# Column sums of weight tiles: one strided reduce on VectorE per quarter, in place of a four-step tree and of one-column matmuls

### What is the reference?

```python
xn = _layernorm(x, axis=-1)                       # x is [2, 8192, 4096]
# block mask of 32x32 blocks: a block is kept if any of its mask entries is nonzero
w_masked = weight * elem_mask                     # [4096, 4096]
s = einsum('bsk,nk->bsn', xn, w_masked)
# base linear layer with a mixture of 4 active LoRA experts of rank 8
y = einsum('bth,oh->bto', xn, W_base) + b_base
z = einsum('bth,erh->bter', xn, A)                # A, Bm: active experts
contribs = einsum('bter,eor->bteo', z, Bm) * 2.0
alpha = softmax(log(prior + 1e-12) + logits, axis=-1)
g = silu(y + einsum('bteo,bte->bto', contribs, alpha))
x = x + s * g
```

### What was edited?

The tree of three or four adds becomes one `tensor_reduce` over a strided view of the quarter (128 sums of 8 elements that lie 128 apart), and for quarters 1 to 3 one add onto the accumulator. Base tiles 4 to 6 and masked tiles 1 to 3 no longer get their sums by 32 one-column matmuls: VectorE reduces them too, and `wsum` closes them with two one-column matmuls each. Base tiles 0 to 3 and masked tile 0 keep theirs. In the start phase the wait for the constants moves behind the first wave, the order of the products and statistics of token tile 1 changes, and the broadcasts of token tile 1 move some products later. VectorE's order in the start phase and in output tiles 1 to 6 is changed to match.

```diff
--- before.py
+++ after.py
@@ -332,13 +332,13 @@
     def s_idx(i, t):
         return 4 * i + t
 
-    FIRST_SPLIT = NE + NU
+    FIRST_SPLIT = NU + 1
 
     def sum_y(i):
-        return i if i < NE else FIRST_SPLIT + NE - NU + 2 * (i - NE)
+        return i if i < NU else 2 * NU + 2 * (i - NU)
 
     def sum_s(i):
-        return NE + i if i < NE else FIRST_SPLIT + NE - NU + 1 + 2 * (i - NE)
+        return NU + i if i < NU else 2 * NU + 1 + 2 * (i - NU)
 
     def early_tile(i):
         o = 3 * NK * TB + (8 + 8 * (i - NU)) * TB
@@ -469,12 +469,10 @@
                     base_part(n, 0, q, 4 * q + p)
                 for i in range(n + 1):
                     base_part(i, 0, q, 4 * q + n)
-                if q == 0 and n == 0:
-                    eng.wait_ge(init_c, 16)
-                for i in range(NU):
-                    if n == 3:
-                        tile_sum(misc[:, 256 + i:257 + i], y_tile(i), 8 * q, 8 * q + 8,
-                                 opens=i == 0)
+            if q == 0:
+                eng.wait_ge(init_c, 16)
+            for i in range(NU):
+                tile_sum(misc[:, 256 + i:257 + i], y_tile(i), 8 * q, 8 * q + 8, opens=i == 0)
 
         def base_rest(i):
 
@@ -673,40 +671,33 @@
         eng.wait_ge(ws_d, NU)
         bcast_mean(0)
         early_chunks(6, 0, 24, 32)
-        bank_free(eng, "r", 4, 1)
-        tile_sum(bank("r", 4, 1)[:, 0:1], early_tile(4), 0, NK)
+        early_chunks(4, 1, 24, 28)
         bcast_rstd(0)
-        bank_free(eng, "r", 5, 1)
-        tile_sum(bank("r", 5, 1)[:, 0:1], early_tile(5), 0, NK)
-        eng.wait_ge(ws_d, 5)
-        early_chunks(4, 1, 24, 32)
+        early_chunks(4, 1, 28, 32)
+        early_chunks(5, 1, 24, 32)
         zw_rows(0)
-        bank_free(eng, "r", 6, 1)
-        tile_sum(bank("r", 6, 1)[:, 0:1], early_tile(6), 0, NK)
-        eng.wait_ge(ws_d, 6)
-        early_chunks(5, 1, 24, 32)
+        early_chunks(6, 1, 24, 32)
         lora_start(0)
         stat_group(1, 0)
         sq_sum(1, 0)
         stat_group(1, 1)
         sq_sum(1, 1)
-        eng.wait_ge(ws_d, 7)
-        early_chunks(6, 1, 24, 32)
+        base_rest(0)
         stat_group(1, 2)
         stat_group(1, 3)
-        base_rest(0)
+        base_rest(1)
         sq_sum(1, 2)
         sq_sum(1, 3)
-        base_rest(1)
         base_rest(2)
-        bcast_mean(1)
         base_rest(3)
 
         for j in range(NP):
             y_pair(2, j)
-            if j == 1:
+            if j == 0:
+                bcast_mean(1)
+            if j == 2:
                 bcast_rstd(1)
-            if j == 3:
+            if j == 4:
                 zw_rows(1)
             if j == 6:
                 lora_start(1)
@@ -774,14 +765,16 @@
         s_chunks(0, 3, 0, 32)
         for i in range(1, NU):
             s_chunks(i, 0, 0, 32)
-            eng.wait_ge(texp_d, i + 1)
-            tile_sum(misc[:, 256:257], s_tile(i), 0, NK)
             s_chunks(i, 1, 0, 24)
             if i + 1 < NU:
-                eng.wait_ge(ws_d, sum_s(i) + 1)
+                eng.wait_ge(ws_d, sum_s(i))
                 mask_sum(i + 1)
             s_chunks(i, 1, 24, 32)
-            s_chunks(i, 2, 0, 32)
+            s_chunks(i, 2, 0, 12)
+            eng.wait_ge(ws_d, sum_s(i))
+            eng.wait_ge(texp_d, min(i + 2, NU))
+            wsum(sum_s(i), whi[:], wlo[:], 256)
+            s_chunks(i, 2, 12, 32)
             s_chunks(i, 3, 0, 32)
         for i in range(NU, NN):
             bank_free(eng, "y", i, 3)
@@ -794,19 +787,14 @@
                     mm.then_inc(y_cl, 1)
             for t in range(t0, NT):
                 if i < NE and t == t0:
-                    y_group(i, t, 0, 8)
-                    eng.wait_ge(ws_d, sum_s(i))
-                    mask_sum(i)
-                    y_group(i, t, 8, NK)
-                elif i == NE and t == 1:
-                    y_group(i, t, 0, 16)
+                    y_group(i, t, 0, 12)
                     eng.wait_ge(ws_d, sum_y(i))
                     mask_sum(i)
                     wsum(sum_y(i), whi[:], wlo[:], 256)
-                    y_group(i, t, 16, NK)
+                    y_group(i, t, 12, NK)
                 else:
                     y_group(i, t)
-                    if i > NE and t == 0:
+                    if i >= NE and t == 0:
                         eng.wait_ge(ws_d, sum_y(i))
                         mask_sum(i)
                         wsum(sum_y(i), whi[:], wlo[:], 256)
@@ -830,32 +818,21 @@
 
         def tree(buf, q, acc):
 
-            o = q * 1024
-
-            def done():
-                steps["tree"] += 1
-                return steps["tree"]
-
-            if steps["sg"]:
-                eng.wait_ge(sg_d, steps["sg"])
+            v = buf[:, quarter(q)].rearrange("p (kc m) -> p m kc", m=128)
             if steps["tree"]:
                 eng.wait_ge(tree_d, steps["tree"])
-            eng.tensor_tensor(sb[:], buf[:, o:o + 512], buf[:, o + 512:o + 1024], ALU.add
-                              ).then_inc(tree_d, 1)
-            eng.wait_ge(tree_d, done())
-            eng.tensor_tensor(sb[:, 0:256], sb[:, 0:256], sb[:, 256:512], ALU.add
-                              ).then_inc(tree_d, 1)
-            eng.wait_ge(tree_d, done())
             if q == 0:
-                eng.tensor_tensor(acc, sb[:, 0:128], sb[:, 128:256], ALU.add
+                eng.tensor_reduce(acc.rearrange("p (m one) -> p m one", one=1), v, AX.X, ALU.add
                                   ).then_inc(tree_d, 1)
-                done()
+                steps["tree"] += 1
             else:
-                eng.tensor_tensor(sb[:, 0:128], sb[:, 0:128], sb[:, 128:256], ALU.add
-                                  ).then_inc(tree_d, 1)
-                eng.wait_ge(tree_d, done())
+                if steps["sg"]:
+                    eng.wait_ge(sg_d, steps["sg"])
+                eng.tensor_reduce(sb[:, 0:128].rearrange("p (m one) -> p m one", one=1), v,
+                                  AX.X, ALU.add).then_inc(tree_d, 1)
+                eng.wait_ge(tree_d, steps["tree"] + 1)
                 eng.tensor_tensor(acc, acc, sb[:, 0:128], ALU.add).then_inc(tree_d, 1)
-                done()
+                steps["tree"] += 2
 
         def split(acc, hi, lo):
             eng.wait_ge(tree_d, steps["tree"])
@@ -895,7 +872,7 @@
 
         def texp_evac(i):
             eng.wait_ge(mask_mm, i + 1)
-            if i >= NE:
+            if i >= NU:
                 eng.wait_ge(ws_mm, sum_y(i) + 1)
             if i > 1:
                 eng.wait_ge(ring_us[slot("w", i - 2, 3)], emptied("w", i - 2, 3))
@@ -1208,31 +1185,28 @@
         fin_rstd(0)
         r_evac(5, 0)
         mean_evac(0)
-        sums_evac(4, bank("r", 4, 1)[:, 0:1], wbs[:, 4:5])
         fin_alpha(0)
         rstd_evac(0)
         r_evac(6, 0)
-        sums_evac(5, bank("r", 5, 1)[:, 0:1], wbs[:, 5:6])
         fin_zw(0)
         r_evac(4, 1)
-        sums_evac(6, bank("r", 6, 1)[:, 0:1], wbs[:, 6:7])
         add_squares(1, 12)
+        add_squares(1, 13)
         y_evac(0, 0)
-        add_squares(1, 13)
         y_evac(1, 0)
         r_evac(5, 1)
         add_squares(1, 14)
+        add_squares(1, 15)
         y_evac(2, 0)
-        add_squares(1, 15)
+        fin_mean(1)
         y_evac(3, 0)
+        fin_rstd(1)
         r_evac(6, 1)
         add_squares(2, 0)
-        fin_mean(1)
         add_squares(2, 1)
-        fin_rstd(1)
-        add_squares(2, 2)
         mean_evac(1)
         fin_alpha(1)
+        add_squares(2, 2)
         add_squares(2, 3)
         rstd_evac(1)
         fin_zw(1)
@@ -1298,30 +1272,38 @@
         y_evac(3, 3)
         mask_red(2, 3)
         for i in range(1, NU):
+            for q in range(4):
+                tree_w(i, q)
+            split_tile(sum_s(i))
             if i == 2:
-                mask_red(3, 0)
-                mask_red(3, 1)
-            sums_evac(sum_s(i), misc[:, 256:257], wms[:, i:i + 1])
-            s_evac(i, 0)
-            if i == 2:
-                mask_red(3, 2)
-                mask_red(3, 3)
-            s_evac(i, 1)
+                for q in range(4):
+                    mask_red(3, q)
             if i + 1 < NU:
                 texp_evac(i + 1)
-                for q in range(4):
-                    wm_mult(i + 1, q)
+                wm_mult(i + 1, 0)
+                wm_mult(i + 1, 1)
             else:
                 mask_red(NU, 0)
                 mask_red(NU, 1)
+            sums_evac(sum_s(i), misc[:, 256:257], wms[:, i:i + 1])
+            s_evac(i, 0)
+            s_evac(i, 1)
+            if i + 1 < NU:
+                wm_mult(i + 1, 2)
+                wm_mult(i + 1, 3)
+            else:
+                mask_red(NU, 2)
+                mask_red(NU, 3)
+                tree_wb(NU, 0)
             s_evac(i, 2)
             if i + 1 == NU:
-                mask_red(NU, 2)
-                mask_red(NU, 3)
+                for q in range(1, 4):
+                    tree_wb(NU, q)
```

(14 more changed lines are left out.)

### Where does the old version spend its time?

The page is one execution under the profiler, slowest core; times in us unless marked ns, Lnnn a source line. Parts: engine busy times, 40 slices in busy tenths (PEclk is TensorE's granted clock), DMA queues, the critical chain, the costliest instruction groups (busy, mean ns, idle before and its releaser), DMA issues.

```text
span 1843.3 us, 28870 instructions; the slowest of 8 cores (1841.0 to 1843.3 us)
## 1 busy us (share of the span) xinstructions
PE 1820.7 (99%) x9478; PEld 835.7 (45%) x9478; DVE 1270.2 (69%) x2040; ACT 278.7 (15%) x321; POOL 398.1 (22%) x356
## 2 busy tenths in 40 slices
PE   6999999999999999999999999999999999999999
PEld 3454444444444444444444444444444444444444
DVE  5577964877776766676766676766766766767665
ACT  2334300111111101111111111111111111111110
POOL 3321431222111112121121121221211121211221
PEclk9999999999999999999999999999999999999999
DMA  9997697665544555444555544545445555445551
GB/s 148 163 171 148 173 258 238 209 219 160 163 140 124 163 165 165 148 127 142 169 160 155 149 136 144 162 159 160 146 123 155 171 160 150 135 134 165 161 159 35
DMA packets 106275, 290.92 MB, mean 158 GB/s; under 512 B 11920, under 2 KB 12304, under 8 KB 106128
## 3 DMA queue, kind: packets, MB, share of 16 engines
q1 hardware_dynamic: 54864, 196.37, 34.3%
q10 hardware_dynamic: 37296, 67.27, 12.4%
q0 software_dynamic: 13968, 25.43, 9.1%
HBM read 279.33 MB, written 35.13 MB: 171 GB/s over the span
## 4 chain that ended last, share of the span: by engine, by line
PE 97%; DVE 1%; issue 1%; DMA 1%; DVEq 0%; ACTq 0%; POOLq 0%
PE pb L602 47%; PE pb L624 40%; PE pb L460 3%; PE pb L497 2%; PE pb L448 1%; PE pb L519 1%; PE pb L560 1%; DMA cst_sb<-cst 0%; PE pb L580 0%; PE pb L614 0%; DMA wbuf<-wbp 0%; PE pb L508 0%; PE pb L530 0%; DVE lbp L936 0%; DVE gbuf L1046 0%
## 5 line engine op out<-in xcount | busy, mean ns | idle before, releaser
L602 PE MATMUL pb<-xn,wbuf 128*128 128x512 bf16 x4064 | 884.7, 379 | 0.0
L624 PE MATMUL pb<-xn,wbuf 128*128 128x512 bf16 x3392 | 739.8, 379 | 0.0
L602 PEld LDWEIGHTS pb<-xn,wbuf 128*128 128x128 bf16 x4064 | 394.7, 98 | 471.2 <-issue 0.4
L624 PEld LDWEIGHTS pb<-xn,wbuf 128*128 128x128 bf16 x3392 | 327.5, 98 | 393.8 <-issue 6.3
L1514 POOL TENSOR_TENSOR xres<-xres,gbuf 128x512 f32<-128x512 f32 x127 | 187.5, 1476 | 710.7 <-DVE gbuf L1083 693.0
L843 DVE TENSOR_TENSOR sb<-wbuf 128x512 f32<-128x512 bf16 x212 | 198.4, 936 | 137.8 <-ACT wbuf L1394 101.5
L1508 POOL TENSOR_TENSOR gbuf<-gbuf,rbc 128x512 f32<-128x512 f32 x128 | 156.6, 1225 | 616.0 <-ACT gbuf L1417 615.8
L1417 ACT ACTIVATE gbuf<-gbuf,cst_sb 128x512 f32<-128x512 f32 x128 | 91.9, 721 | 862.5 <-DVE gbuf L1054 862.5
L1394 ACT CAST wbuf<-stage 128x1024 bf16<-128x1024 f32 x112 | 116.0, 1041 | 541.1 <-issue 494.1
L921 DVE TENSOR_TENSOR wbuf<-stage,texp 128x1024 bf16<-128x1024 f32 x128 | 159.6, 1256 | 1.3 <-DVE texp L903 1.0
L1078 DVE SCALAR_TENSOR_TENSOR sb<-mbc,wms,pb 128x512 f32<-128x512 bf16 x127 | 94.6, 745 | 93.8 <-PE pb L602 73.3
(11 more groups left out here) (144 smaller groups left out, 582.2 us busy)
## 6 DMA issues: line engine op xcount, KB each, us to landing
stage<-mkp SPq DMA_DIRECT2D x128, 512.0 KB, 4.7
stage<-wp SPq DMA_DIRECT2D x128, 512.0 KB, 5.3
stage<-wbp SPq DMA_DIRECT2D x112, 512.0 KB, 4.0
xres<-xa ACTq DMA_DIRECT2D x128, 256.0 KB, 4.3
out<-xres ACTq DMA_DIRECT2D x127, 256.0 KB, 2.3
xn<-xa POOLq DMA_DIRECT2D x64, 256.0 KB, 9.0
wbuf<-wbp POOLq DMA_DIRECT2D x12, 256.0 KB, 9.0
xn<-wbp POOLq DMA_DIRECT2D x12, 256.0 KB, 9.7
```

The source lines that it names most:

```text
L602: mm = eng.matmul(bank("s", i, t)[:], w[:, kc * 128:(kc + 1) * 128], xq(t, kc), start=kc == 0, stop=kc == NK - 1)
L624: mm = eng.matmul(bank("y", i, t)[:], w[:, kc * 128:(kc + 1) * 128], xq(t, kc), start=False, stop=kc == NK - 1)
```

### How fast was the old version?

| what | value |
|---|---|
| time, median of 3 | 1845.02 us |
| the profiled execution | 1844.73 us, span 1843.3 us on the slowest core |
| granted TensorE clock, all cores | 0.999 to 1.000 of full |
| TensorE matmul busy | 1820.7 us (99%) |
| VectorE busy | 1270.2 us (69%) |
| ScalarE, GpSimd busy | 278.7 us (15%), 398.1 us (22%) |
| matmuls of the two main lines (L602, L624) | 884.7 + 739.8 us |
| VectorE busy of 20 us, stretch 180 to 200 us | 18.49 us |
| VectorE busy of 20 us, stretch 200 to 220 us | 17.62 us |
| VectorE busy of 20 us, stretch 220 to 240 us | 18.42 us |
| VectorE busy of 20 us, stretches 240, 260, 280 us | 14.67, 10.85, 8.30 us |

### What happened to the run time?

Run time went up by 2.5%.

The changed kernel takes 1891.91 us (median); the kernel before took 1845.02 us. The ratio is 1.025, with a 95% interval of 1.0236 to 1.0263. The cores no longer agree. In the profiled execution cores 2 to 7 have spans of 1866.6 to 1869.3 us, about 26 us more than before, at a mean granted clock of 0.993 to 0.994; cores 0 and 1 have 1889.0 and 1888.0 us at 0.979. In the three executions that count, those in which no die as a whole was slowed, two, six and two cores lay between 1887.8 and 1890.5 us.

A forecast was written before the change was run, and what follows sets the result against it. TensorE, busy 1820.7 of 1843.3 us, was taken as the bound; net 4.5 us of removed matmuls, 3 to 4 us of closed waits and 0.5 us at the start made 8.5 us, less 2 us given back: 1838.5 us, range 1834.5 to 1843.

The forecast's parts named there:

- The twelve extra quarters fit into VectorE's idle time from 245 to 320 us: Masked tiles 1 to 3: their 12 extra quarters of sums fit VectorE's idle time there, VectorE being 69% busy.
- VectorE's sums themselves should get shorter: VectorE's tile sums: first tree step alone 0.94 us, mask reduces of 1,024 elements 1.21 us; buys nothing directly.
- My strongest case for slower: Strided reduce costs 4 us, not 1.2; VectorE needs about 34 us per 55 us, becomes the bound; about 1880 us; slower 0.07.
- The sum, 8.5 us gained on TensorE: Before about 320 us: net 4.5 us of one-column matmuls, 3 to 4 us of waits closed, 0.5 us at the start.
- the give-back: Between 180 and 240 us: TensorE, arriving about 6 us earlier, waits on VectorE for squares, statistics or masked tiles; 2 us.
- the early stands of 1.62 and 1.32 us: TensorE between 124 and 135 us: with 1.04 us, 4.0 us waiting on token tile 1's statistics; 3 to 4 us closed.

### Why was the prediction wrong?

I had forecast 1838.5 us; the kernel took 1891.91 us.

**The main cause.** The change gives VectorE six more tile sums between 243 and 450 us, and VectorE finishes most of them after the point at which TensorE, which works in a fixed order, has to close them. TensorE stands still for 2.2 to 5.8 us at five places, and its clock falls behind four of these stands. With these six sums cut to a quarter of their length, and everything else as changed, the kernel took 1842.33 us. Here is masked tile 1 in the changed kernel on core 0, VectorE first, then TensorE (start, duration, [idle <-releaser]):

```profile
243.79 1.93 DVE L825 TENSOR_REDUCE wred<-wbuf 128x128 f32<-128x1024 bf16 x1
...
250.81 1.87 DVE L831 TENSOR_REDUCE sb<-wbuf 128x128 f32<-128x1024 bf16 x1 [0.17 <-DVE wred L834]
...
254.05 0.29 DVE L880 TENSOR_SCALAR texp<-pb 128x128 bf16<-128x128 f32 x1 [0.24 <-DVE wlo L842]
```

```profile
244.27 4.48 PE L600 MATMUL pb<-xn,wbuf 128*128 128x512 bf16 x20
254.59 0.16 PE L571 MATMUL pb<-cst_sb,whi 128*128 128x1 bf16 x1 [5.84 <-DVE texp L880]
```

The sum takes VectorE 10 us and stands ahead of the mask of tile 2 (`texp`). The kernel before evacuated that mask already here:

```profile
250.49 0.28 DVE L903 TENSOR_SCALAR texp<-pb 128x128 bf16<-128x128 f32 x1
```

TensorE is through its ready matmuls at 248.75 us; the sum is ready at 253.80 us and the mask, for which the same matmul waits, at 254.34 us. In the same way the four mask reduces behind the sum of masked tile 2 come 4.83 us late, and the sum of base tile 4 4.00 us late. That a later closing place would remove the stands was not tested; these times only suggest it.

**"The twelve extra quarters fit into VectorE's idle time from 245 to 320 us": this step failed.** I took each quarter for about 1.2 us and compared a total with a total. A quarter takes 2.4 to 2.5 us from start to start, twice as much: 1.91 us for the reduce, 0.29 us for the add and the gaps between. And idle time between 240 and 300 us (26 us before) doesn't help a sum that is wanted at a fixed place: at masked tile 1 TensorE stood still for 5.84 us. I overlooked the 12 quarters of base tiles 4 to 6 here: their sums fall between 325 and 450 us, where VectorE was already busy for 35 to 41 of 50 us. With masked tiles 1 to 3 given back to TensorE the kernel still took 1856.25 us.

**"VectorE's sums themselves should get shorter": wrong, but not the cause.** The reduce over elements that lie 128 apart takes 1.91 us, while the mask reduce, also 1,024 elements but side by side, takes 1.21 us. The reduce and its add (2.20 us) replace four steps of 2.17 us in all. Put alone into the kernel before, the reduce made VectorE busy for 1279.2 us instead of 1270.2 and left the time at 1845.22 us; the old tree in the changed kernel still gave 1874.67 us. The Trainium skill (SBUF — State Buffer, the note on cachelines in "Door 1: The DMA port swizzle") says that SBUF is read at full speed while successive accesses stay in one 16-byte line; the stride here is 256 bytes, and 1.91 against 1.21 us agrees with that, though the two reduces also differ in type. My strongest case for slower, a reduce of 4 us that makes VectorE the bound of every tile, had the right direction and the wrong mechanism. On the cores at full clock each output tile from 7 on takes 55.84 us as before.

**The sum, 8.5 us gained on TensorE and 2 us given back: the gain was made, and the give-back was too small.** Blocks of 32 one-column matmuls at 0.81 us each went, and so did nearly all of the early stands of 1.62 and 1.32 us, which waited for statistics, and the one of 1.04 us, which I had also put down to statistics though its row names no engine ("issue"). In the run with the short sums the pair products of token tile 2 began at 128.59 us instead of 136.10, 7.5 us earlier. But they need banks that VectorE has yet to empty:

```profile
128.59 0.38 PE L448 MATMUL pb<-xn,wbuf 128*128 128x512 bf16 x1
129.74 0.38 PE L448 MATMUL pb<-xn,wbuf 128*128 128x512 bf16 x1 [0.77 <-DVE gbuf L1025]
133.51 1.86 PE L448 MATMUL pb<-xn,wbuf 128*128 128x512 bf16 x4 [3.40 <-DVE xn L1049]
135.17 0.63 PE L544 MATMUL pb<-xres,cst_sb 128*128 128x512 bf16 x1
135.60 4.17 PE L448 MATMUL pb<-xn,wbuf 128*128 128x512 bf16 x12
```

VectorE has the last of these evacuations behind the statistics of token tile 1 in its order. The stands cost 4.2 us, and the next 17 matmuls take 6.10 us from start to start, where 3.7 us is usual (216 ns each), so another 2.4 us. At 145 us the lead is 0.4 us (145.32 against 145.70), and at 210 us it still is. What stays is the three blocks of masked tiles 1 to 3, 2.3 us after their closing matmuls, and the whole is 2.8 us (1842.33 against 1845.11 us). I had put the give-back at 2 us and between 180 and 240 us: wrong in size and place. (VectorE was 88 to 92% busy there before, not 85 to 92%.) So with the six sums cut short the rest of the change gains 2.8 us, not 6.5.

**The clock, which the prediction left out.** On core 3 the granted clock falls to 0.70, 0.55 and 0.86 in the stretches around the three longest stands, and to 0.72 behind the stand of 2.77 us. These are rows by stretch (length, busy time of TensorE, its weight loads, VectorE, ScalarE and GpSimd, then the granted clock):

```profile
249.00:256.00 7.00, 1.18 (x6) 0.34 (x5) 5.97 (x8) 0.00 (x0) 0.13 (x1) 0.70 0.85 114
...
284.00:290.00 6.00, 4.78 (x14) 1.91 (x15) 3.82 (x4) 0.00 (x0) 0.00 (x0) 0.55 0.97 293
290.00:318.00 28.00, 28.00 (x133) 12.66 (x131) 20.39 (x22) 3.89 (x4) 5.85 (x4) 1.00 0.69 227
```

These means mix the two levels, 1.2 and 2.4 GHz: behind the stand of 4.82 us the granted clock is 0.50 from 285 to 289 us, the lower one, and 20 matmuls took 6.5 us instead of 4.5. The Trainium skill (TensorE: Matmul & The Clock Gate, Part 1) describes this gate as two states, set by how busy TensorE has been; these rows agree. At the start of output tile 8 core 3 is 28.5 us behind the run with the short sums (525.97 against 497.52 us). The stands from 240 us on add up to 20.4 us (5.8, 4.8, 4.0, 2.8, 2.2 and 0.7), and the slower matmuls behind four of them to about 6.7 us. Of the other 1.4 us, 0.45 us are there ahead of the first of these stands (244.88 against 244.43 us); the rest fits 0.16 us at each of the six, the time by which a matmul otherwise starts before the end of the one ahead of it.

**The last 20 us, on the slowest cores, are clock and not waiting.** Core 0 has the same stands up to 337 us and then hardly one:

```profile
370.00:400.00 30.00, 29.63 (x120) 12.30 (x122) 25.51 (x32) 1.44 (x2) 6.68 (x6) 0.81 0.56 169
400.00:440.00 40.00, 39.63 (x158) 16.45 (x160) 30.97 (x37) 5.42 (x6) 8.72 (x7) 0.81 0.56 163
```

From about 345 to 505 us it is granted a mean of 0.81, and 52 matmuls take 13.8 us instead of 11.4. By tile 8 core 0 is 19.6 us behind core 3 (545.61 against 525.97). The same page of the Trainium skill (Part 1, "Seeing it yourself") says that a peak-current limit takes a whole die to 13/16 of the clock once three of its cores run dense matmuls. The level agrees with the 0.81 here and the rest does not: only two of this die's four cores have it in this execution, and in the kernel before all eight cores were granted 0.999 to 1.000. Why the level of 0.81 comes in the changed kernel, and not in the kernel before or in the one with the tree kept, whose waits are almost the same, is not settled. That it explains the 17 us between those two kernels was read from the spans and this trace, not tested by a run of its own. The changed kernel was also not timed again beside the other runs, so something in its own session is not ruled out, though the kernel before took 1845.02 us in the one and 1845.11 us in the other.

### What carries over to other kernels?

When work moves from a saturated engine to one that is 69% busy, don't compare totals: find the instruction that will wait for the result, read when it runs and what stands ahead of the work in the other engine's fixed queue. Here the move took 4.9 us off TensorE, in blocks of 0.81 us, and brought stands of up to 5.8 us each. Price a strided operation by a run of that access pattern, not by the row of a contiguous one, and add the clock to the price of every stand: the time lost is the stand plus the slower matmuls behind it. A lead on the bounding engine is worth something only as far as the next buffer that another engine has to free.

### What did the runs show of the hardware that I had not expected?

- A VectorE reduce of 1,024 bf16 elements per partition to 128 sums of elements 256 bytes apart took 1.91 us, and one of 1,024 contiguous int32 elements to 32 sums 1.21 us.
- TensorE's clock fell behind stands of 2.77, 3.4, 4.0, 4.8 and 5.8 us and stayed full behind one of 2.22 us (52 matmuls in 11.38 us). The slower matmuls cost 1.3 to 2.4 us behind each of these, and 2.95 us behind one of 3.38 us with the masked tiles given back.
- In the changed kernel the pair of cores 0 and 1 was granted 0.81 of the clock for some 160 us and was 20 us longer for it, while the other cores ran the same program without it; in two other timed executions three pairs and one pair had such spans.
- One step of the tree (256 float32 sums on VectorE) took 1.19 us while GpSimd was at work and 0.43 us otherwise; the strided reduce at the same place took 1.92 us beside GpSimd, no longer than its mean of 1.91 us.
